# A graph kernel's scores masked by one minimum with a table, read from PSUM, and VectorE's steps of a turn in another order

**Profiler page.** How to read it: one execution, slowest core, us unless ns; L and a number is a source line. 1 busy time by engine, 2 the same in 40 slices (tenths; PEclk the granted TensorE clock), 3 DMA queues, 4 the chain that set the end, 5 groups by cost and what they waited for, 6 DMA issues and landing times.

```text
span 770.3 us, 16121 instructions
## 1 busy us (share of the span) xinstructions
PE 738.8 (96%) x6461; PEld 455.4 (59%) x6461; DVE 608.3 (79%) x1521; ACT 370.3 (48%) x651; POOL 238.0 (31%) x269
## 2 busy tenths in 40 slices
PE   8989899999999999999999999999999999999878
PEld 6555556666665666666566666656666665566545
DVE  6798879787787978878797887879788787958654
ACT  5766273553727355362735536273553627335230
POOL 2341524224152422315242231524223152421210
PEclk9899999999999999999999999999999999999989
DMA  9613414244351514434152443414234441503121
GB/s 317 189 43 76 129 38 109 63 88 120 76 125 28 123 63 87 121 77 123 37 113 66 83 123 73 124 39 111 68 83 125 76 120 36 112 30 43 42 42 42
DMA packets 123804, 68.95 MB, mean 90 GB/s; under 512 B 99408, under 2 KB 120400, under 8 KB 123728
## 3 DMA queue, kind: packets, MB, share of 16 engines
q1 hardware_dynamic: 123728, 67.91, 36.2%
HBM read 30.93 MB, written 12.58 MB: 56 GB/s over the span
## 4 chain that ended last, share of the span: by engine, by line
PE 63%; DVE 29%; issue 4%; ACT 3%; POOL 1%; POOLq 0%; DVEq 0%
PE bank L1105 50%; PE bank L1202 4%; DVE yz_lo L910 4%; PE bank L1179 4%; PE bank L1217 2%; DVE An L851 1%; DVE rdeg_h L792 1%; DVE a L828 1%; DVE amax L830 1%; DVE a L832 1%; DVE x L899 1%; ACT h2n L607 1%; DVE x L885 1%; DVE esum L838 1%; DVE deg L774 1%
## 5 line engine op out<-in xcount | busy, mean ns | idle before, releaser
L482 POOL TENSOR_TENSOR rstd<-ve,minus_half 128x1 f32<-128x1 f32 (+1 forms) x80 | 63.6, 795 | 302.2 <-DVE ve L808 163.9
L1179 PE MATMUL bank<-WselfT_hi,h2Tp 128*128 128x384 f16 x384 | 101.9, 327 | 0.0
L493 POOL TENSOR_TENSOR hn<-h,hn 128x384 f16<-128x384 f32 x60 | 56.2, 967 | 110.6 <-DVE a L832 110.6
L1105 PE MATMUL bank<-hTp,G_hi 128*128 128x512 f16 x288 | 87.8, 387 | 1.1 <-DVE hTp L763 1.1
L502 POOL TENSOR_TENSOR x<-xin,bias 128x384 f32<-128x384 f32 x64 | 61.9, 999 | 84.1 <-DVE Fn L866 69.7
L1105 PE MATMUL bank<-WrevT_hi,yz_hi 128*128 128x384 f16 x192 | 63.4, 330 | 12.2 <-DVE x L899 12.0
L676 ACT ACTIVATE yz_hi<-bank 128x256 f16<-128x256 f32 (+1 forms) x128 | 51.9, 487 | 47.5 <-PE bank L1217 47.5
L653 ACT ACTIVATE yz_hi<-bank 128x512 f16<-128x512 f32 x96 | 48.8, 612 | 49.1 <-PE bank L1202 49.1
L1105 PE MATMUL bank<-WadjT_hi,yz_hi 128*128 128x384 f16 x192 | 63.5, 331 | 7.4 <-DVE yz_lo L910 7.2
L904 DVE SCALAR_TENSOR_TENSOR yz_lo<-bank,yz_hi 128x512 f16<-128x512 f32 x96 | 59.0, 683 | 11.9 <-ACT yz_hi L653 11.7
L607 ACT ACTIVATE h2n<-x,nmr,rstd 128x384 f16<-128x384 f32 x64 | 45.1, 704 | 47.2 <-DVE nmr L813 46.0
(11 more groups left out here) (179 smaller groups left out, 1651.0 us busy)
## 6 DMA issues: line engine op xcount, KB each, us to landing
xin<-in_x SPq DMA_DIRECT2D x16, 768.0 KB, 4.7
out<-x SPq DMA_DIRECT2D x64, 192.0 KB, 1.9
adj_l<-in_adj_lay SPq DMA_DIRECT2D x32, 256.0 KB, 4.0
adj_n<-in_adj_nat SPq DMA_DIRECT2D x32, 128.0 KB, 2.4
w1s<-in_w SPq DMA_DIRECT2D x3, 576.0 KB, 11.7
x<-in_w SPq DMA_DIRECT2D x3, 384.0 KB, 5.1
h2n<-in_w SPq DMA_DIRECT2D x1, 576.0 KB, 7.3
yz_lo<-in_w SPq DMA_DIRECT2D x1, 576.0 KB, 8.2
```

The costliest lines, as they stand in the source:

```text
L482: nc.gpsimd.tensor_tensor(rstd[:, ln, part], ve[:, ln, part], minus_half[:, part], ALU.pow).then_inc(signal, 1)
L493: nc.gpsimd.tensor_tensor(hn[:, t.par, i, 1], h0[:, i], hn[:, t.par, i, 0], ALU.subtract).then_inc(g_h_lo, 1)
L1105: last = nc.tensor.matmul(to, lhsT, rhs, start=(k == 0), stop=(k == len(products) - 1))
L1179: last = nc.tensor.matmul(ps(B_SELF[i], D), lhsT, rhs, start=False, stop=(k == len(g) - 1))
```

**Starting point.**

- median of 3 runs: 771.91 us (770.95 to 772.44)
- the profiled execution: 772.14 us, span 770.3 us
- busy share of the span: PE 96%, PE weight load 59%, VectorE 79%, ScalarE 48%, GpSimd 31%
- granted TensorE clock, mean: 0.989 of full speed
- chain that ended last: PE 63%, VectorE 29%, issue 4%, ScalarE 3%, GpSimd 1%
- PE's weight loads (line 1105) waiting for VectorE's result (line 899): 17.9 us, 15 times, longest 1.3 us
- the same, waiting for VectorE's low parts (line 910): 13.5 us, 17 times, longest 4.1 us

**Computes.**

```python
h = relu(layernorm(x))
att = (h @ W1.T + b1) @ (h @ W2.T + b2).T / 28.0
dia = softmax(where(adj == 0, -1e9, att))
prior = softmax(where(adj == 0, -1e9, 6.0 * adj))
fusion = softmax(where(adj == 0, -1e9, dia * prior))
g1 = fusion @ h @ W3.T + b3
g2 = softmax(where(adj == 1, -1e9, att)) @ g1 @ W4.T + b4
x = x + g1 + g2
h = relu(layernorm(x))
ctx = adj @ (h @ Wadj.T + badj) / deg + adj.T @ (h @ Wrev.T + brev) / rdeg + h @ Wself.T + bself
x = x + ctx + relation_rows(adj)
```

**Change tried.**

- The scores stay in PSUM, and VectorE takes their minimum with a table `top`, which is huge where the score counts and a large negative number where it doesn't. ScalarE's copy to `sc`, the product and the sum are gone. `mask` keeps its edge half alone.
- Masks and degrees of the next turn are split into `count_edges`, `degrees`, `edge_mask` with `edge_rows`, and `score_masks`. The first three stand between the residuals of the turn; only `score_masks` stays in front of the scores.
- The first of the four splits of the first aggregate half goes before the last `norm1_shift`.
- The first tile's result is finished (three steps) before the fusion; before, one step stood ahead of the fusion and two behind it.
- The masked value is -2**57, and waits follow the new order; the first turn's masks, made by ScalarE, are changed alike.

```diff
-BIG = 1e9 / ATT_SCALE
+BIG = 2.0 ** 57
+FAR, NEAR = 2.0 ** 60, 2.0 ** 24
...
-        mask = sb("mask", [P, 2 * TILES, N])
-        neg = sb("neg", [P, 2 * TILES, N])
+        mask = sb("mask", [P, TILES, N])
+        top = sb("top", [P, 2 * TILES, N])
...
-        sc = sb("sc", [P, TILES, N])
...
-                    pool.wait_ge(v_a, t.plus(1).count(3, 3))
+                    pool.wait_ge(v_a, t.plus(1).count(2, 2))
                     low_h(t.plus(2))
...
-                nc.scalar.activation(mask[:, 0:TILES], adj_i, ACT.Copy).then_inc(s_mask, 1)
-                nc.scalar.activation(mask[:, TILES:], adj_i, ACT.Identity, bias=1.0, scale=-1.0).then_inc(s_mask, 1)
-                nc.scalar.activation(neg[:, 0:TILES], adj_i, ACT.Identity, bias=minus_big[:], scale=BIG).then_inc(s_mask, 1)
-                nc.scalar.activation(neg[:, TILES:], adj_i, ACT.Copy, scale=-BIG).then_inc(s_mask, 1)
+                nc.scalar.activation(mask[:], adj_i, ACT.Copy).then_inc(s_mask, 1)
+                nc.scalar.activation(top[:, 0:TILES], adj_i, ACT.Identity, bias=minus_big[:], scale=BIG * FAR).then_inc(s_mask, 1)
+                nc.scalar.activation(top[:, TILES:], adj_i, ACT.Identity, bias=near_big[:], scale=-BIG * NEAR).then_inc(s_mask, 1)
...
-            def copy_scores(t):
-
-                act.wait_ge(att_full, t.count(1, 1))
-                nc.scalar.activation(sc[:], ps(B_ATT, TILES * N).rearrange("p (t j) -> p t j", t=TILES),
-                                     ACT.Copy).then_inc(s_sc, 1)
-
             def exp_scores(t):
-                act.wait_ge(v_a, t.count(3, 3))
+                act.wait_ge(v_a, t.count(2, 2))
...
-            def masks(t):
-                adj_f = mask[:, 0:TILES]
+            def count_edges(t):
                 dve.wait_ge(nat_in[t.par], t.dma(2, 2))
-                nc.vector.tensor_copy(adj_f, adj_n[:, t.par, :, 0]).then_inc(v_adj, 1)
-                dve.wait_ge(v_adj, t.count(5, 1))
-                nc.vector.tensor_scalar(mask[:, TILES:], adj_f, -1.0, 1.0, ALU.mult, ALU.add).then_inc(v_adj, 1)
-                nc.vector.tensor_scalar(neg[:, 0:TILES], adj_f, -1.0, BIG, ALU.add, ALU.mult).then_inc(v_adj, 1)
-                nc.vector.tensor_scalar(neg[:, TILES:], adj_f, -BIG, None, ALU.mult).then_inc(v_adj, 1)
                 nc.vector.tensor_reduce(deg[:], adj_n[:, t.par].rearrange("p t k j -> p k t j"), AX.X,
                                         ALU.add).then_inc(v_adj, 1)
 
+            def edge_mask(t):
+                nc.vector.tensor_copy(mask[:], adj_n[:, t.par, :, 0]).then_inc(v_adj, 1)
+
+            def score_masks(t):
+                adj_i = adj_n[:, t.par, :, 0]
+                nc.vector.tensor_scalar(top[:, 0:TILES], adj_i, -1.0 / FAR, BIG * FAR, ALU.add, ALU.mult).then_inc(v_adj, 1)
+                nc.vector.tensor_scalar(top[:, TILES:], adj_i, 1.0 / NEAR - 1.0, -BIG * NEAR, ALU.add,
+                                        ALU.mult).then_inc(v_adj, 1)
+
             def degrees(t):
-                dve.wait_ge(v_adj, t.count(5, 5))
+                dve.wait_ge(v_adj, t.count(4, 1))
                 nc.vector.tensor_scalar(degc[:], deg[:], 1.0, None, ALU.max).then_inc(v_deg, 1)
                 nc.vector.tensor_scalar(noedge[:], deg[:, 0], 0.0, None, ALU.is_equal).then_inc(v_deg, 1)
                 dve.wait_ge(v_deg, t.count(5, 1))
                 nc.vector.reciprocal(rdeg[:], degc[:]).then_inc(v_deg, 1)
 
             def edge_rows(t):
+                dve.wait_ge(v_adj, t.count(4, 2))
                 dve.wait_ge(v_deg, t.count(5, 3))
-                nc.vector.tensor_tensor(edges[:], mask[:, 0:TILES],
+                nc.vector.tensor_tensor(edges[:], mask[:],
                                         noedge[:].unsqueeze(2).broadcast_to([P, TILES, N]),
                                         ALU.add).then_inc(v_deg, 1)
 
...
             def shift_scores(t):
 
-                dve.wait_ge(s_sc, t.count(1, 1))
+                dve.wait_ge(v_adj, t.count(4, 4))
+                scores = ps(B_ATT, TILES * N).rearrange("p (t j) -> p t j", t=TILES)
+                dve.wait_ge(att_full, t.count(1, 1))
                 nc.vector.tensor_tensor(a[:].rearrange("p (m t) j -> p m t j", m=2),
-                                        sc[:].unsqueeze(1).broadcast_to([P, 2, TILES, N]),
-                                        mask[:].rearrange("p (m t) j -> p m t j", m=2), ALU.mult).then_inc(v_a, 1)
-                dve.wait_ge(v_a, t.count(3, 1))
-                nc.vector.tensor_tensor(a[:], a[:], neg[:], ALU.add).then_inc(v_a, 1)
-                dve.wait_ge(v_a, t.count(3, 2))
+                                        scores.unsqueeze(1).broadcast_to([P, 2, TILES, N]),
+                                        top[:].rearrange("p (m t) j -> p m t j", m=2), ALU.min).then_inc(v_a, 1)
+                dve.wait_ge(v_a, t.count(2, 1))
                 nc.vector.tensor_reduce(amax[:], a[:], AX.X, ALU.max).then_inc(v_f, 1)
                 dve.wait_ge(v_f, t.count(8, 1))
                 nc.vector.tensor_tensor(a[:], a[:], amax[:].unsqueeze(2).broadcast_to([P, 2 * TILES, N]),
...
+                if more:
+                    count_edges(n)
                 if more2:
                     norm0_shift(m)
                 residual0(t, 0)
                 norm1_shift(t, 0)
+                if more:
+                    degrees(n)
                 residual0(t, 1)
                 split_h2(t, 0)
                 norm1_shift(t, 1)
+                if more:
+                    edge_mask(n)
+                    edge_rows(n)
                 residual0(t, 2)
                 split_h2(t, 1)
                 norm1_shift(t, 2)
...
                     low_weight("WrevT", w1s[:, 1], 3, (s_W1_hi, 2), v_W1_lo)
                 residual0(t, 3)
                 split_h2(t, 2)
+                split_agg(t, 0, 0)
                 norm1_shift(t, 3)
-                for q in range(4):
+                for q in range(1, 4):
                     split_agg(t, 0, q)
                 split_h2(t, 3)
                 if start:
                     rank_rows()
                     low_weight("WselfT", w1s[:, 2], 4, (s_W1_hi, 3), v_W1_lo)
                 if more:
-                    masks(n)
-                    degrees(n)
+                    score_masks(n)
                     shift_scores(n)
                 for q in range(4):
                     split_agg(t, 1, q)
                 if more:
-                    edge_rows(n)
                     mean_scales(n)
                     weights(n)
                     off_edge_weights(n)
-                result_self(t, 0)
+                result(t, 0)
                 if more:
                     fusion(n)
-                result_adj(t, 0)
-                result_rev(t, 0)
                 result(t, 1)
                 result(t, 2)
...
                 if more:
                     pe.wait_ge(s_drow, n.count(1, 1))
-                    pe.wait_ge(s_sc, n.count(1, 1))
+                    pe.wait_ge(v_a, n.count(2, 1))
```

More of the change, by code:

```diff
@@ L176, in build @@
         minus_big = sb("minus_big", [P, 1])
+        near_big = sb("near_big", [P, 1])
         adj_n = sb("adj_n", [P, 2, TILES, 2, N], I32)
         adj_l = sb("adj_l", [P, TILES, 2 * P], I32)
-        mask = sb("mask", [P, 2 * TILES, N])
-        neg = sb("neg", [P, 2 * TILES, N])
+        mask = sb("mask", [P, TILES, N])
+        top = sb("top", [P, 2 * TILES, N])
         edges = sb("edges", [P, TILES, N])
@@ L266, in build @@
         s_agg_hi = sem("s_agg_hi")
-        s_sc = sem("s_sc")
         s_exp = sem("s_exp")
@@ L469, in _ @@
             nc.gpsimd.memset(minus_big[:], -BIG).then_inc(consts_ready, 1)
+            nc.gpsimd.memset(near_big[:], BIG * NEAR - BIG).then_inc(consts_ready, 1)
             def rest_of_constants():
@@ L685, in turn @@
                     copy_drow(n)
-                    copy_scores(n)
                 for q in range(4):
@@ L697, in _ @@
             first = Turn(0, 0)
-            act.wait_ge(consts_ready, 2)
+            act.wait_ge(consts_ready, 3)
             nc.scalar.activation(table[:], minus_half[:, 0:1], ACT.Copy)
@@ L719, in _ @@
             high_h(second, 1)
-            copy_scores(first)
             act.wait_ge(rows_full, 1)
@@ L1069, in _ @@
             absmax(mx[:, 1, 1:2], W4T, AX.XY, v_mx)
-            dve.wait_ge(s_mask, 4)
-            nc.vector.tensor_reduce(deg[:], adj_n[:, 0].rearrange("p t k j -> p k t j"), AX.X, ALU.add).then_inc(v_adj, 5)
+            dve.wait_ge(s_mask, 3)
+            nc.vector.tensor_reduce(deg[:], adj_n[:, 0].rearrange("p t k j -> p k t j"), AX.X, ALU.add).then_inc(v_adj, 4)
             low_second(0)
@@ L1076, in _ @@
             low_second(1)
-            dve.wait_ge(consts_ready, 3)
+            dve.wait_ge(consts_ready, 4)
             shift_scores(first)
@@ L1346, in _ @@
             W34_job(1)
-            pe.wait_ge(s_sc, 1)
+            pe.wait_ge(v_a, 1)
             W34_job(2)
```

**Predicted.** PE was taken as the bound, busy 96% of the span; 15 turns of 1.2 + 0.2 us of hold-ups, 21 us, less 1 us for a later h2, gave 771.9 - 20 = about 752 us, range 748 to 759.

**Outcome.** New time over old: 0.9732, so faster.

The changed kernel takes 751.14 us, median of 4 runs (750.66 to 751.53), against 771.62 us before (770.95 to 772.44). The ratio is 0.9732, 95% interval 0.972 to 0.9744: 20.5 us or 2.7% faster. The forecast was 752 us, faster.

A forecast was written before the change was run, and what follows sets the result against it.

The forecast's parts named there:

- one large and one small place: Third tile's reverse product waits for bank 0, 1.2 us a turn; second tile's neighbour product waits for aggregate splits, about 0.2 us.
- Two ways to an earlier release, a shorter chain and a new order: VectorE's splits end about 1.2 us earlier, `An` about 1.5; first result ahead of the fusion takes another 2 us off.
- Bank 0 free about 2 us ahead of the request, the fusion weights `Fn` 1.7 us ahead of theirs: Bank 0 released near 353, asked for at about 354.9; `Fn` due near 354.7, its transposes on PE at about 356.4.
- ScalarE's copies of the second aggregate half don't start earlier: Copies start at 345.45, 0.41 us each, so splits end only about 1.2 us earlier though scores are done near 345.1.
- The minimum's share: In VectorE's stretch from 342.52 to 356.17, one of the two 0.7 us passes over the scores is taken out.
- The size of the hold-ups, 1.2 + 0.2 us in each of 15 turns: PE's waits for bank 0 and for the aggregate splits, 21 us over 15 turns, were to go.
- The loss of 1 us by a later h2: Edge mask and `edges` between residuals may make the second tile's h2 0.4 us later; 1 us taken off the gain.
- The strongest way to the other side, residuals and h2 delayed by 1.5 us a turn: Early degree work and split overfill gaps; PE waits 1.5 us more before aggregates each turn: about 774 us; slower 0.03.

**Why the prediction was right.**

**The main cause.** The time was set by how late VectorE freed one PSUM bank. PE's third reverse product of a turn writes bank 0, which the first tile's result had to leave first, and PE stood still for it 1.03 us in every steady turn, and 0.18 us more before a neighbour product that waits for the low parts of the aggregates. After the change, which makes VectorE's work ahead of that release shorter and puts the first result ahead of the fusion, both are gone: a steady turn went from 44.98 to 43.77 us, and PE is busy through all 612.73 us of turns 1 to 14. That it is the release and not the amount of work was shown by a kernel in which VectorE did the same work in another order, the first result ahead of the fusion: 757.0 us, with turns of 43.95 us.

**Point by point.**

- *What bounds the kernel: PE, held up in each turn at one large and one small place.* Right. After the change 93% of the chain that ended last is PE, 63% before.
- *Two ways to an earlier release, a shorter chain and a new order.* Right, and they overlap. The order alone took 757.0 us. Moving the degree work, edge mask and edge rows alone took 755.1 us with turns of 43.76 us. The changed kernel with the old order of result and fusion took 752.5 us with turns of 43.77 us. Counted from the start of a turn, the bank came free at 37.0 us before and comes free at 34.0 after, and PE asks for it at 35.7: 1.3 us earlier was needed, 3.0 us came. The rest is slack: 1.7 us.
- *Bank 0 free about 2 us ahead of the request, the fusion weights `Fn` 1.7 us ahead of theirs.* Measured 1.7 and 1.4 us.
- *ScalarE's copies of the second aggregate half don't start earlier, so part of the shorter chain stops there.* Right: VectorE idles 0.94 us for them.
- *The minimum's share.* The prediction took one 0.7 us pass out of the chain and expected the whole of it further down. The minimum alone gave only 0.35 us a turn, 765.7 us. It shortened VectorE's stretch by 1.06 us up to the splits, but lost 0.7 us again: the sum that makes `edges`, the edge rows, then began 0.07 us after one of GpSimd's subtractions, in place of 0.05 us ahead of it, and took 1.12 us instead of 0.42. The changed kernel escapes this, since `edges` stands between the residuals (0.43 us there). This was no term of the sum, and it didn't touch the total.
- *The size of the hold-ups, 1.2 + 0.2 us in each of 15 turns.* A little too large. The prediction read the 1.24 us of idle time before the weight load as loss. That time holds the gap that PE leaves anyway, so PE lost 1.03 us there and 1.21 in all. And the last of the fifteen turns gained 0.49 us only: it had taken 44.26 us before, since GpSimd has no low part to make in it and the mean scales took 0.16 us instead of 0.88. That makes 16.3 us in turns 1 to 14. In turn 0 the weight load waited 1.25 us for the bank as well, a loss of 1.0 us that is gone after the change: 17.3 in all, in place of 21.
- *The loss of 1 us by a later h2.* It didn't come. The later h2 was just in time: the aggregates' products start at the same point of the turn as before, 17.8 us into it, and with the degree work, edge mask and edge rows moved alone the turn was as short as in the changed kernel.
- *The strongest way to the other side, residuals and h2 delayed by 1.5 us a turn.* It didn't come. The third residual starts 0.36 us later, more than the 0.22 us of its gap, but the fourth only 0.06 us later, and PE loses nothing.

**What the sum missed.** The mechanism was right, but that the total came within 1 us of the forecast is in part luck. The sum had 21 us of hold-ups less 1 us for a later h2; the hold-ups gave 17.3 us, the 1 us didn't come, and some 3 us came from places that the sum doesn't have. Between the two traces, 21 us apart, these are 0.6 us ahead of turn 0, 1.1 us in turn 0 beside the bank, and 1.9 us in the last turn.

The granted clock was 0.95 up to turn 1 and 0.93 in the last turn before, and 0.98 and 0.96 after. In the last turn PE waits for the low parts of the aggregates, 3.9 us before and 3.4 after. A stretch at a granted clock of 0.50, the 1.2 GHz level, began within that wait and lasted about 6.8 us before and 3.4 after. How long PE runs at that level isn't settled by the change: the changed kernel with the old order of result and fusion, whose wait was 3.4 us too, had two such stretches and a last turn of 47.1 us, as before. With the degree work, edge mask and edge rows moved alone the steady turns were as short as in the changed kernel, yet its last turn took 48.5 us. The kernel before had a mean clock of 0.989 to 0.995 over its runs. In its one run at 0.995 it took 770.0 us, and the four runs of the changed kernel, all at 0.995, took 750.7 to 751.5. At the same clock the difference is 18.9 us. What makes the clock come back sooner after the change stays open.

**What to carry to other kernels.**

When PE waits for a PSUM bank, look at the whole chain of the engine that frees it, and put the step that frees it as early as its own inputs allow: here changing the order of two groups of steps, with no work saved, gave 15 of the 20 us. Work that has its inputs early belongs into gaps where that engine waits anyway; a small overrun of such a gap need not cost anything, as long as the engine that bounds the kernel isn't waiting for it (here a step came 0.36 us later and PE lost nothing). Once the wait is gone, the other parts of a change are slack and not time, so price a change by the wait that is left and not by the sum of its parts.

**What the runs showed of the hardware.**

When a VectorE step with both inputs in SBUF meets a GpSimd step that reads and writes SBUF, one of the two takes longer. The mean scales, 8 elements a row, took 0.87 us beside GpSimd's subtraction and 0.16 us without it. A sum of 128x256 (`edges`) took 1.12 us where it began 0.07 us after the third of GpSimd's subtractions (342.53 against 342.46). In the kernel before it began 0.05 us ahead of that one (349.00 against 349.06) and took 0.42 us, and GpSimd's subtraction took 1.13 us instead of 0.91. So what counts is which of the two begins first, and a tenth of a microsecond can decide it. When GpSimd's four subtractions were made to run 4.6 us later in the turn, the two VectorE steps took 0.41 and 0.16 us and two others grew, from 0.41 to 0.70 and from 0.76 to 1.48 us. Reductions and steps that read PSUM didn't grow. The Trainium skill, page "SBUF — State Buffer", section "SBUF: two separate sides", says that VectorE with two SBUF inputs and GpSimd reading SBUF lock a shared pair of ports, that the one that starts first has it for its whole instruction, and that the other one "fully blocks". The traces agree: the mean scales last until about when GpSimd's step ends, 344.45 against 344.42 us in one turn.

Taking the masked minimum straight from PSUM took 0.69 us for 128x512 in the changed kernel and 0.65 us with the minimum alone; the product on a copy in SBUF had taken 0.64. So leaving out ScalarE's copy cost VectorE at most 0.05 us.
